# A two-image vision tower: head value weights multiplied with the output weight on chip

## The chip, the cores and the metric

The kernel runs on one NeuronCore of a Trainium2 chip. Its engines are TensorE (PE; its weight loads, which overlap matmuls, are shown apart as PEld), VectorE (DVE), ScalarE (ACT), GpSimd (POOL) and SyncE (SP), which here only issues DMAs. They share an on-chip memory (SBUF) and eight accumulation banks (PSUM) of 128 partitions x 512 fp32 values; TensorE writes into the banks, and DVE or ACT evicts them. The metric is the time of one execution on the device in microseconds, lower is better; a row of a profile is one profiled execution.

## The reference

Two images are cut into 256 patches each and embedded (width 128). Then come two transformer layers with linear attention, a final norm and a head to width 192, and after that a second linear attention block and a gated feed-forward block. The change lies in the attention of the two layers:

```python
for i in range(ln1_g.shape[0]):                       # 2 layers
    y = _ln(x, ln1_g[i], ln1_b[i])                    # x: 2 x 256 x 128
    q, k, v = jnp.split(y @ qkv_w[i], 3, axis=-1)     # 8 heads of 64 each
    ...
    q = jax.nn.softmax(q, axis=-1) * scale
    k = jax.nn.softmax(k, axis=-2)
    ctx = jnp.einsum('bhnd,bhne->bhde', k, v)
    att = jnp.einsum('bhnd,bhde->bhne', q, ctx)
    ...
    x = x + att @ out_w[i] + out_b[i]
    y = _ln(x, ln2_g[i], ln2_b[i])
    x = x + gelu(y @ ff1_w[i] + ff1_b[i]) @ ff2_w[i] + ff2_b[i]
```

## The kernel before

Everything is fp32, or split into a high and a low part in fp32r where q, k and the first feed-forward matmul are made. A **step** s is one layer of one image: steps 0 and 1 are layer 0 of images 0 and 1, steps 2 and 3 are layer 1. Within a step the 256 tokens are two tiles of 128, and the 8 heads are four pairs (`PAIRS`), since a pair has 2 x 64 = 128 rows.

The order of the work is written out by hand, one instruction list for each engine; the engines meet only in semaphores. An engine works its list in order, so an instruction that waits holds all behind it. On TensorE the list mixes the steps: while step 0's attention goes on, step 1's k and q are made, and so on.

The values v are never made. For a step the list does this:

- `keys_of_y` (L375) gives y-transposed times the softmaxed keys: 128 x 512 for all heads, in one bank. DVE evicts its first half to `ykey`, then ACT the second.
- `context` (L382) multiplies it with the value weights, pair by pair (four matmuls of 128x128, two in each half). Of each 128x128 product only the two 64x64 blocks on the diagonal are the contexts of heads.
- `context_block` copies them, scaled, into the block-diagonal tile `ctxbd`: DVE the upper left blocks (L1004), ACT the lower right ones (L1533). The rest of `ctxbd` is zero from a memset at the start.
- `context_out` (L388) multiplies it with the output weight (four matmuls of 128x128), and ACT scales the four results by the keys' inverse sums into `cw` (`context_scaled`, L1536).
- `turn_q` (L370) transposes the normalised q, `qn`, which GpSimd makes (L1805) from q and DVE's inverse sums `rqsum` (L994); `attend` (L394) multiplies it with `cw`, and DVE adds the result to x (L1008). Then come DVE's moments, rstd on GpSimd (L1787), xn on DVE (L947), the transposition L328 and the feed-forward matmuls L401, L408 and L413.

```python
def context(s, half):
    for p in (2 * half, 2 * half + 1):
        at = 2 * INNER + p * P
        mm = nc.tensor.matmul(CTX_BANK[s][:, p * P:(p + 1) * P], qkvw[s // IMAGES][:, at:at + P],
                              ykey[:, p * P:(p + 1) * P], start=True, stop=True)
```

SyncE issues all 23 loads at the start, in a fixed order. The last seven are layer 0's value weights (`v0`), the small `aout`, `rest1` (layer 1's output and feed-forward weights, 768 KB), `qkv1`, `proj`, `fc` and `rest0` (the same of layer 0). TensorE waits for `rest0` ahead of `context_out(0)`.

Of the kernel before, what the change touches and what calls it, by code (L numbers as in the profile page):

```python
# [8 lines left out]
ALU = mybir.AluOpType  # L9
# [3 lines left out]
P = 128  # L13
# [44 lines left out]
def build(nc, small, convb, norm_rows0, norm_rows1, embed0, patches1, qkv_w, rest_w, rows, mix, fc_w, proj_w,  # L58
          head_w, aqkv_w, aout_w, out):
    with ExitStack() as ctx:  # L60
# [63 lines left out]
        def bias_row(name, n=0, width=D):  # L124
# [30 lines left out]
        ctxbd = sb("ctxbd", [P, PAIRS, P])  # L155
# [39 lines left out]
        CTX_BANK = [bank[7], bank[2], bank[0], bank[6]]  # L195
        CW_BANK = [bank[2], bank[6], bank[3], bank[3]]
# [22 lines left out]
        centred3, centred_last, coefficients_ready, context3_done, context3_ready, context_block_ready_act = (  # L219
            sem(n) for n in ("centred3", "centred_last", "coefficients_ready", "context3_done", "context3_ready", "context_block_ready_act",))  # L220
        context_block_ready_dve, context_done, context_out_done, context_scaled_ready, conv_done, denominator3_ready = (
            sem(n) for n in ("context_block_ready_dve", "context_done", "context_out_done", "context_scaled_ready", "conv_done", "denominator3_ready",))
# [36 lines left out]
        def _(sp):  # L259
# [46 lines left out]
        def _(pe):  # L306
# [71 lines left out]
            def context(s, half):  # L378
# [164 lines left out]
            pe.wait_ge(consts_set, 15)  # L543
# [37 lines left out]
            pe.wait_ge(keys_of_y_ready_dve, 1)  # L581
            pe.wait_ge(loaded["v0"], 16)
            context(0, 0).then_inc(context_done, 1)
# [6 lines left out]
            pe.wait_ge(keys_of_y_ready_act, 1)  # L590
            context(0, 1).then_inc(context_done, 1)
            k_high(1, 3)
            k_low(1, 3).then_inc(k_done, 1)
            q_high(1, 0)
# [3 lines left out]
            pe.wait_ge(context_block_ready_act, 1)  # L598
            pe.wait_ge(context_block_ready_dve, 1)
            pe.wait_ge(loaded["rest0"], 16)  # L600
            context_out(0).then_inc(context_out_done, 1)
# [20 lines left out]
            pe.wait_ge(keys_of_y_ready_dve, 2)  # L622
            context(1, 0).then_inc(context_done, 1)
            pe.wait_ge(keys_of_y_ready_act, 2)
            context(1, 1).then_inc(context_done, 1)
            pe.wait_ge(q_normalised, 3)
            turn_q(1, 0).then_inc(q_turned, 1)
            pe.wait_ge(context_block_ready_dve, 2)
            pe.wait_ge(context_block_ready_act, 2)
            context_out(1).then_inc(context_out_done, 1)  # L630
# [32 lines left out]
            ff2(0, 3).then_inc(ff2_done, 1)  # L663
            pe.wait_ge(x_new, 2)
# [65 lines left out]
            pe.wait_ge(keys_of_y_ready_dve, 3)  # L730
            context(2, 0).then_inc(context_done, 1)
            pe.wait_ge(q_normalised, 5)
            turn_q(2, 0).then_inc(q_turned, 1)
            q_low(3, 1).then_inc(q_done, 1)
            pe.wait_ge(keys_of_y_ready_act, 3)
            context(2, 1).then_inc(context_done, 1)
            pe.wait_ge(k_tokens_dve, 4)
            keys_of_y(3, 0).then_inc(keys_of_y_done, 1)
            pe.wait_ge(context_block_ready_dve, 3)
            pe.wait_ge(context_block_ready_act, 3)  # L740
            context_out(2).then_inc(context_out_done, 1)
# [8 lines left out]
            pe.wait_ge(keys_of_y_ready_dve, 4)  # L750
            context(3, 0).then_inc(context_done, 1)
# [4 lines left out]
            pe.wait_ge(keys_of_y_ready_act, 4)  # L756
            context(3, 1).then_inc(context_done, 1)
            pe.wait_ge(q_normalised, 7)
            turn_q(3, 0).then_inc(q_turned, 1)
            pe.wait_ge(context_block_ready_dve, 4)  # L760
            pe.wait_ge(context_block_ready_act, 4)
            context_out(3).then_inc(context_out_done, 1)
# [163 lines left out]
        def _(dve):  # L926
# [75 lines left out]
            def context_block(s):  # L1002
                src = CTX_BANK[s][0:DH, :].rearrange("p (c d) -> p c d", c=PAIRS)
                return nc.vector.tensor_scalar(ctxbd[0:DH, :, 0:DH], src[:, :, 0:DH], DH ** -0.5, None, ALU.mult)  # L1004
# [159 lines left out]
            dve.wait_ge(context_done, 2)  # L1164
            context_block(0).then_inc(context_block_ready_dve, 1)
            dve.wait_ge(k_done, 8)
            k_max(1, 1).then_inc(k_max_ready, 1)
# [808 lines left out]
```

## Time and profile before

| | us |
|---|---|
| median of 3 runs | 131.50 |
| lowest, highest | 131.13, 131.67 |
| the profiled execution | 131.33 |
| its span, first to last instruction | 129.5 |
| TensorE busy | 118.7 |
| VectorE, ScalarE, GpSimd busy | 76.2, 64.3, 48.7 |

Busy time says how much an engine did, not whether the end waited for it. For this the chain that ended last is read: from the last instruction back to what released it, or to the instruction ahead of it on its engine. A wait is shown in the timeline in brackets, as the idle time before an instruction and its releaser. A pass of a matmul is one MATMUL record; its end is modelled, and neighbours overlap, so the distance between starts tells more than a duration.

### The profile page before, as it was taken

How to read it: one execution, taken by the hardware profiler on the slowest of the kernel's cores; microseconds unless marked ns; L12 is line 12 of the kernel's file. 1: busy time of each engine (PE TensorE's matmuls, PEld its weight loads, DVE VectorE, ACT ScalarE, POOL GpSimd, SP SyncE). 2: the span in 40 equal slices, each digit the busy share in tenths (PEclk: the TensorE clock that was granted, in tenths of full speed). 3: DMA queues.
4: the chain of work that ended last, by engine and by line, in shares of the span. 5: the costliest groups of instructions: out<-in, count | busy, mean ns of one | idle time of the engine just before them, and what ended most of it. 6: DMA issues, size and time to landing. Idle time of an engine off the chain costs nothing.

```text
span 129.5 us, 2185 instructions
## 1 busy us (share of the span) xinstructions
PE 118.7 (92%) x820; PEld 103.5 (80%) x820; DVE 76.2 (59%) x239; ACT 64.3 (50%) x153; POOL 48.7 (38%) x60
## 2 busy tenths in 40 slices
PE   6999959999999999898999999669889988999991
PEld 6999958986987889796876989658578777998991
DVE  6000284897677945669999876347678478065002
ACT  3000153835397395467773649733772835423520
POOL 0000024034797575416759356086409123022000
PEclk9999999999999999999999999999999999999999
DMA  4999899999100000000000000000000000000101
GB/s 109 364 424 418 244 432 384 339 416 407 74 0 0 0 3 0 5 0 0 0 0 0 5 0 3 0 0 0 8 0 0 0 0 0 5 0 0 61 0 61
DMA packets 3884, 12.18 MB, mean 94 GB/s; under 512 B 441, under 2 KB 1817, under 8 KB 3618
## 3 DMA queue, kind: packets, MB, share of 16 engines
q1 hardware_dynamic: 3874, 12.05, 24.8%
q8 instruction: 6, 0.10, 0.3%
q14 instruction: 4, 0.03, 0.1%
HBM read 11.65 MB, written 0.39 MB: 93 GB/s over the span
## 4 chain that ended last, share of the span: by engine, by line
PE 65%; DVE 9%; DMA 9%; ACT 8%; SPq 3%; issue 3%; POOL 2%; DVEq 0%; ACTq 0%; POOLq 0%
DMA norm_rows_sb<-in_norm_rows 9%; PE bank L499 6%; PE bank L375 5%; PE bank L394 5%; PE bank L413 4%; PE bank L319 4%; PE bank L388 3%; PE bank L382 3%; PE bank L340 3%; PE bank L352 3%; SPq L261 3%; PE bank L365 3%; PE bank L485 2%; PE bank L401 2%; PE bank L370 2%
## 5 line engine op out<-in xcount | busy, mean ns | idle before, releaser
L1787 POOL TENSOR_TENSOR rstd<-mv,minus_half 128x2 f32<-128x2 f32 x14 | 10.0, 714 | 39.5 <-DVE mv L934 39.1
L1805 POOL TENSOR_TENSOR qn<-q,rqsum 128x512 f32<-128x512 f32 x8 | 8.3, 1044 | 12.7 <-DVE rqsum L994 12.7
L1566 ACT ACTIVATE patches_sb<-bank,fcb 128x256 f32<-128x256 f32 x12 | 5.1, 471 | 10.5 <-PE bank L496 10.5
L1525 ACT ACTIVATE kexp<-bank,nkmax 128x256 f32<-128x256 f32 x16 | 7.4, 470 | 5.7 <-DVE nkmax L974 5.7
L413 PE MATMUL bank<-restw,hid 128*128 128x128 f32 x64 | 8.8, 281 | 1.0 <-ACT hid L1540 1.0
L394 PEld LDWEIGHTS bank<-cw,qT 128*128 128x128 f32 x64 | 8.1, 191 | 1.7 <-issue 1.0
L499 PE MATMUL bank<-projw,patches_sb 128*128 128x192 f32 x48 | 9.4, 331 | 0.0
L394 PE MATMUL bank<-cw,qT 128*128 128x128 f32 x64 | 9.0, 285 | 0.1
L413 PEld LDWEIGHTS bank<-restw,hid 128*128 128x128 f32 x64 | 7.8, 191 | 1.6 <-ACT hid L1540 1.4
L319 PE MATMUL bank<-embed_sb 128*128 128x128 f32 x64 | 8.5, 288 | 0.0
L319 PEld LDWEIGHTS bank<-embed_sb 128*128 128x128 f32 x64 | 8.1, 200 | 0.3 <-DMA embed_sb<-in_embed 0.2
L1515 ACT ACTIVATE x<-bank 128x128 f32<-128x128 f32 x4 | 1.1, 282 | 14.3 <-DVE stats L928 14.3
L499 PEld LDWEIGHTS bank<-projw,patches_sb 128*128 128x128 f32 x48 | 7.6, 189 | 0.5 <-ACT patches_sb L1566 0.4
L319 PE MATMUL bank<-embed_sb,patches_sb 128*128 128x128 f32 x64 | 8.0, 278 | 0.0
L375 PE MATMUL bank<-ktok,y 128*128 128x512 f32 x16 | 8.0, 600 | 0.0
L1540 ACT ACTIVATE hid<-bank,small_sb 128x256 f32<-128x256 f32 x16 | 6.5, 473 | 2.9 <-PE bank L408 2.9
L319 PEld LDWEIGHTS bank<-embed_sb,patches_sb 128*128 128x128 f32 x64 | 7.5, 192 | 0.2 <-DMA patches_sb<-in_patches 0.2
L974 DVE TENSOR_REDUCE nkmax<-bank 128x2 f32<-128x512 f32 x8 | 5.5, 686 | 3.3 <-PE bank L359 3.2
L928 DVE BATCH_NORM_STATS2 stats<-bank 128x6 f32<-128x128 f32 x4 | 1.1, 271 | 10.4 <-PE bank L324 10.4
L1536 ACT ACTIVATE cw<-bank,rksum 128x128 f32<-128x128 f32 x16 | 4.8, 368 | 4.2 <-PE bank L388 4.1
L1797 POOL TENSOR_TENSOR xb<-x,rows_sb 128x256 f32<-128x256 f32 x8 | 5.9, 732 | 1.6 <-DVE y L943 0.9
L408 PE MATMUL bank<-yT_lo,ff1w_hi 128*128 128x256 f32 x16 | 5.2, 325 | 0.9 <-POOL yT_lo L1790 0.9
(168 smaller groups left out, 341.4 us busy)
## 6 DMA issues: line engine op xcount, KB each, us to landing
embed_sb<-in_embed SPq DMA_DIRECT2D x3, 768.0 KB, 6.9
patches_sb<-in_patches SPq DMA_DIRECT2D x2, 1024.0 KB, 12.5
restw<-in_rest_w SPq DMA_DIRECT2D x2, 768.0 KB, 16.7
qkvw<-in_qkv_w SPq DMA_DIRECT2D x3, 256.0 KB, 11.7
qkvw<-in_qkv_w SPq DMA_DIRECT2D x1, 768.0 KB, 16.5
fcw<-in_fc_w SPq DMA_DIRECT2D x1, 768.0 KB, 18.4
embed_sb<-in_embed SPq DMA_DIRECT2D x1, 576.0 KB, 4.1
aqkvw<-in_aqkv_w SPq DMA_DIRECT2D x1, 576.0 KB, 12.8
```

The lines of the kernel that those rows point to most:

```text
L319: mm = nc.tensor.matmul(CONV_BANK[i][t][:, 0:D], left, embed_sb[:, c, 0:D], start=(c == 0), stop=False)
L375: return nc.tensor.matmul(YK_BANK[s][:], y[s % IMAGES][:, t, :], ktok[:, t, :], start=(t == 0), stop=(t == TILES - 1))
L394: mm = nc.tensor.matmul(ATT_BANK[s][t][:, 0:D], qT[:, t, c * P:(c + 1) * P], cw[:, c, :], start=(c == 0), stop=(c == PAIRS - 1))
L408: return nc.tensor.matmul(FF1_BANK[s][c // 2][:, (c % 2) * TOKENS:(c % 2 + 1) * TOKENS], ff1w_parts[l][0][:, c * P:(c + 1) * P], yT_lo[i][ ...
L413: mm = nc.tensor.matmul(FF2_BANK[s][t][:, 0:D], hid[:, c, t * P:(t + 1) * P], ff2w(s // IMAGES, c), start=(c == 0), stop=(c == FC - 1))
L499: return nc.tensor.matmul(PROJ3_BANK[i][t][:, 0:E], hid3[i][:, c, t * P:(t + 1) * P], projw[:, c, :], start=(c == 0), stop=(c == HC - 1))
L974: return nc.vector.tensor_reduce(nkmax[i][:, 2 * b:2 * b + 2], K_BANK[s][b][:].rearrange("p (c t) -> p c t", c=2), AX_X, ALU.max, negate=True)
L1525: return nc.scalar.activation(kexp[:, c, :], K_BANK[s][c // 2][:, (c % 2) * TOKENS:(c % 2 + 1) * TOKENS], ACT.Exp, bias=nkmax[i][:, c:c + ...
L1540: return nc.scalar.activation(hid[:, c, :], FF1_BANK[s][c // 2][:, (c % 2) * TOKENS:(c % 2 + 1) * TOKENS], ACT.Gelu, bias=col("ff1_b", s / ...
L1787: return nc.gpsimd.tensor_tensor(rstd[i][:], mv[i][:, :, 1], minus_half[:], ALU.pow)
L1797: return nc.gpsimd.tensor_tensor(xb[i][:], x[i][:], row.unsqueeze(1).to_broadcast([P, TILES, D]), ALU.add)
L1805: return nc.gpsimd.tensor_tensor(qn[:, t, :].rearrange("p (h d) -> p h d", h=HEADS), q[:, t, :].rearrange("p (h d) -> p h d", h=HEADS), rq ...
```

## The change

Instead of making each head's context and multiplying it with the output weight, the kernel multiplies the value weights with the output weight once for each layer (`value_out`, into `vout`, 8 heads x 128x128), and `ykey` with that in each step.

- `value_out(l)` is 8 matmuls, one for a head, with 64 rows of contraction. The host now hands over the value weights transposed, so that an even head of a pair lies in partitions 0 to 63 and an odd one in 64 to 127. Even and odd heads go to different banks. DVE evicts one bank (even heads, 128x512), ACT the other.
- `context_out(s, half)` is now 4 matmuls a half, one for a head, each with 64 output partitions: 0 to 63 for the even, 64 to 127 for the odd head. It reads `ykey` directly.
- `context`, `context_block`, `ctxbd` and its memset are gone. `vout` lies in a part of the second image's patches, which are no longer needed by then.
- `value_out(0)` stands behind step 1's k matmuls, `value_out(1)` between step 0's and step 1's feed-forward parts.
- `rest0` is loaded right behind `v0`, then `qkv1`, `rest1`, `fc`, `proj`, `aout`.
- Step 2's `context_out` writes bank 7 instead of bank 3.

```diff
+            load(restw[0][:], rest_w[0], "rest0")
+            load(qkvw[1][:], qkv_w[1], "qkv1")
+            load(restw[1][:], rest_w[1], "rest1")
+            load(fcw[:], fc_w, "fc")
+            load(projw[:], proj_w, "proj")
             load(aoutw[:], aout_w, "aout")
-            load(restw[1][:], rest_w[1], "rest1")
-            load(qkvw[1][:], qkv_w[1], "qkv1")
-            load(projw[:], proj_w, "proj")
-            load(fcw[:], fc_w, "fc")
-            load(restw[0][:], rest_w[0], "rest0")
...
+            def value_out(l):
+                for p in range(PAIRS):
+                    for odd in range(2):
+                        rows = slice(odd * DH, (odd + 1) * DH)
+                        at = 2 * INNER + p * P
+                        mm = nc.tensor.matmul(VOUT_BANK[l][odd][:, p * D:(p + 1) * D], qkvw[l][rows, at:at + P],
+                                              outw(l, p)[rows, :], start=True, stop=True)
+                return mm
+
+            def context_out(s, half):
                 for p in (2 * half, 2 * half + 1):
-                    at = 2 * INNER + p * P
-                    mm = nc.tensor.matmul(CTX_BANK[s][:, p * P:(p + 1) * P], qkvw[s // IMAGES][:, at:at + P],
-                                          ykey[:, p * P:(p + 1) * P], start=True, stop=True)
-                return mm
-
-            def context_out(s):
-                for p in range(PAIRS):
-                    mm = nc.tensor.matmul(CW_BANK[s][:, p * D:(p + 1) * D], ctxbd[:, p, :], outw(s // IMAGES, p),
-                                          start=True, stop=True)
+                    for odd in range(2):
+                        n = 2 * p + odd
+                        mm = nc.tensor.matmul(CW_BANK[s][odd * DH:(odd + 1) * DH, p * D:(p + 1) * D],
+                                              ykey[:, n * DH:(n + 1) * DH], vout[s // IMAGES][:, n, :],
+                                              start=True, stop=True)
                 return mm
...
             ff2(0, 3).then_inc(ff2_done, 1)
+            pe.wait_ge(loaded["rest1"], 16)
+            value_out(1).then_inc(value_out_done, 1)
             pe.wait_ge(x_new, 2)
...
             k_max(1, 1).then_inc(k_max_ready, 1)
+            dve.wait_ge(value_out_done, 1)
+            value_out_even(0).then_inc(value_out_ready_dve, 1)
...
             k_exp(1, 2).then_inc(k_exp_ready, 1)
+            act.wait_ge(value_out_done, 1)
+            value_out_odd(0).then_inc(value_out_ready_act, 1)
             k_exp(1, 3).then_inc(k_exp_ready, 1)
```

The order on TensorE in step 0, from the second half of `context` to `context_out(0)`. L352 and L359 make k, L340 and L346 q of step 1. Before:

```order
L382 MATMUL bank7<-ykey,qkvw0 128x128 x2
L352 MATMUL bank1<-yT_hi1,qkw0_hi 128x256
L352 MATMUL bank1<-yT_hi1,qkw0_lo 128x256
L359 MATMUL bank1<-yT_lo1,qkw0_hi 128x256
L340 MATMUL bank4<-qkw0_hi,yT_hi1 128x512
L340 MATMUL bank4<-qkw0_lo,yT_hi1 128x512
L346 MATMUL bank4<-qkw0_hi,yT_lo1 128x512
L340 MATMUL bank3<-qkw0_hi,yT_hi1 128x512
L340 MATMUL bank3<-qkw0_lo,yT_hi1 128x512
L346 MATMUL bank3<-qkw0_hi,yT_lo1 128x512
L388 MATMUL bank2<-restw0,ctxbd 128x128 x4
```

After, from the last matmul of k through the last two of `value_out(0)`'s eight (L385); the lines of q are now L341 and L347, `context_out` is L393, and `vout` shows as a part of `patches1_sb`:

```order
L385 MATMUL bank2<-restw0,qkvw0 128x128
L385 MATMUL bank7<-restw0,qkvw0 128x128
L341 MATMUL bank4<-qkw0_hi,yT_hi1 128x512
L341 MATMUL bank4<-qkw0_lo,yT_hi1 128x512
L347 MATMUL bank4<-qkw0_hi,yT_lo1 128x512
L341 MATMUL bank3<-qkw0_hi,yT_hi1 128x512
L341 MATMUL bank3<-qkw0_lo,yT_hi1 128x512
L347 MATMUL bank3<-qkw0_hi,yT_lo1 128x512
L393 MATMUL bank2<-patches1_sb,ykey 64x128 x8
```

The two halves of `context` have gone from among k's matmuls, and `value_out(0)` stands behind the last of these, ahead of q.

The order on TensorE in steps 2 and 3, from step 3's key transpositions (L365) to `context_out(3)`. L370 is `turn_q`, L375 `keys_of_y(3)`, L394 `attend(2)`. Before:

```order
L382 MATMUL bank0<-ykey,qkvw1 128x128 x2
L370 MATMUL bank3<-small_sb,qn 128x128 x4
L346 MATMUL bank2<-qkw1_hi,yT_lo1 128x512
L382 MATMUL bank0<-ykey,qkvw1 128x128 x2
L375 MATMUL bank4<-ktok,y1 128x512
L388 MATMUL bank3<-restw1,ctxbd 128x128 x4
L375 MATMUL bank4<-ktok,y1 128x512
L370 MATMUL bank0<-small_sb,qn 128x128 x4
L394 MATMUL bank2<-cw,qT 128x128 x4
L382 MATMUL bank6<-ykey,qkvw1 128x128 x2
L394 MATMUL bank2<-cw,qT 128x128 x4
L382 MATMUL bank6<-ykey,qkvw1 128x128 x2
```

After (the same operations at L371, L347, L393, L376 and L400):

```order
L371 MATMUL bank3<-small_sb,qn 128x128 x4
L347 MATMUL bank2<-qkw1_hi,yT_lo1 128x512
L393 MATMUL bank7<-patches1_sb,ykey 64x128 x8
L376 MATMUL bank4<-ktok,y1 128x512 x2
L371 MATMUL bank0<-small_sb,qn 128x128 x4
L400 MATMUL bank2<-cw,qT 128x128 x8
L371 MATMUL bank7<-small_sb,qn 128x128 x4
L393 MATMUL bank3<-patches1_sb,ykey 64x128 x8
```

`context_out(2)` moved ahead of both halves of `keys_of_y(3)`, and nothing stands any more among the `attend` matmuls or ahead of `turn_q(3,0)`, the seventh row.

## Rows read from the trace of the kernel before

**Rows 1.** The page: busy time of the engines, and TensorE's granted clock in 40 slices.

```profile
PE 118.7 (92%) x820; PEld 103.5 (80%) x820; DVE 76.2 (59%) x239; ACT 64.3 (50%) x153; POOL 48.7 (38%) x60
...
PEclk9999999999999999999999999999999999999999
```

**Rows 2.** The page: the chain that ended last, shares of the span by engine.

```profile
PE 65%; DVE 9%; DMA 9%; ACT 8%; SPq 3%; issue 3%; POOL 2%; DVEq 0%; ACTq 0%; POOLq 0%
```

**Rows 3.** Groups by line and form: busy us, mean ns of one | idle us before.

```profile
L382 PEld LDWEIGHTS bank<-ykey,qkvw 128*128 128x128 f32 x32 | 4.1, 191 | 0.2 <-ACT ykey L1515 0.2
...
L463 PEld LDWEIGHTS bank<-v,embed_sb 128*96 128x96 f32 x16 | 1.5, 162 | 0.7 <-ACT v L1560 0.6
...
L1000 DVE COPY qT<-bank 128x512 f32<-128x512 f32 x4 | 2.7, 681 | 0.0
```

**Rows 4.** The chain in order of time, steps 0 and 1: start us, us, what.

```profile
33.07 0.45 PE bank L382 x4
...
35.12 0.47 PE bank L340 x2
...
36.52 1.09 PE bank L388 x8
...
42.62 0.98 PE bank L382 x8
...
44.15 1.14 PE bank L388 x8
...
46.05 2.16 PE bank L394 x16
```

**Rows 5.** The same chain between the two feed-forward parts of layer 0.

```profile
52.23 0.50 DVE x L1012 x2
```

**Rows 6.** The same chain, steps 2 and 3.

```profile
67.34 0.44 PE bank L370 x4
...
68.01 0.56 PE bank L382 x4
...
69.43 0.89 PE bank L388 x8
...
71.62 1.17 PE bank L394 x8
...
74.77 0.60 PE bank L370 x4
75.38 1.10 PE bank L388 x8
```

**Rows 7.** Timeline of TensorE at changes of matmul shape: start us, us, engine, line.

```profile
30.82 0.39 PE L328 MATMUL bank<-small_sb,y 128*128 128x128 f32 x2
31.13 1.50 PE L426 MATMUL bank<-alpha_eseg,mix_sb 9*128 9x5 f32 x12
32.56 0.39 PE L352 MATMUL bank<-yT_hi,qkw_hi 128*128 128x256 f32 x1
...
98.02 0.27 PE L334 MATMUL bank<-small_sb,xn 128*64 128x128 f32 x1
98.12 0.27 PE L333 MATMUL bank<-small_sb,xn 128*128 128x128 f32 x1
```

**Rows 8.** Timeline of GpSimd and VectorE in steps 1 to 3, columns as in rows 7.

```profile
43.65 0.70 POOL L1787 TENSOR_TENSOR rstd<-mv,minus_half 128x2 f32<-128x2 f32 x1
...
44.76 0.57 DVE L947 TENSOR_SCALAR xn<-x,mv,rstd 128x128 f32<-128x128 f32 x2
...
65.96 1.05 POOL L1805 TENSOR_TENSOR qn<-q,rqsum 128x512 f32<-128x512 f32 x1 [1.95 <-DVE rqsum L994]
...
73.62 2.04 POOL L1805 TENSOR_TENSOR qn<-q,rqsum 128x512 f32<-128x512 f32 x2 [2.02 <-DVE rqsum L994]
```

**Rows 9.** A DMA issue in SyncE's timeline, and its line among the page's DMA issues.

```profile
16.85 1.91 SPq L261 DMA_DIRECT2D restw<-in_rest_w  x1
...
restw<-in_rest_w SPq DMA_DIRECT2D x2, 768.0 KB, 16.7
```

More of the change, by code:

```diff
@@ L154, in build @@
         ykey = sb("ykey", [P, INNER])
-        ctxbd = sb("ctxbd", [P, PAIRS, P])
+        vout = [patches1_sb[:, 4 * l:4 * (l + 1), :].rearrange("p c t -> p (c t)").rearrange("p (h d) -> p h d", h=HEADS)
+                for l in range(LAYERS)]
         cw = sb("cw", [P, PAIRS, D])
@@ L589, in _ @@
             k_low(1, 2).then_inc(k_done, 1)
-            pe.wait_ge(keys_of_y_ready_act, 1)
-            context(0, 1).then_inc(context_done, 1)
             k_high(1, 3)
             k_low(1, 3).then_inc(k_done, 1)
+            pe.wait_ge(loaded["v0"], 16)
+            pe.wait_ge(loaded["rest0"], 16)
+            value_out(0).then_inc(value_out_done, 1)
+            pe.wait_ge(keys_of_y_ready_dve, 1)
+            pe.wait_ge(keys_of_y_ready_act, 1)
             q_high(1, 0)
@@ L597, in _ @@
             q_low(1, 1).then_inc(q_done, 1)
[L598 to L601, printed above, removed]
+            pe.wait_ge(value_out_ready_dve, 1)
+            pe.wait_ge(value_out_ready_act, 1)
+            context_out(0, 0)
+            context_out(0, 1).then_inc(context_out_done, 1)
             pe.wait_ge(q_normalised, 2)
@@ L621, in _ @@
             attend(0, 1, 1).then_inc(attention_done, 1)
[L622 to L625, printed above, removed]
             pe.wait_ge(q_normalised, 3)
             turn_q(1, 0).then_inc(q_turned, 1)
-            pe.wait_ge(context_block_ready_dve, 2)
-            pe.wait_ge(context_block_ready_act, 2)
-            context_out(1).then_inc(context_out_done, 1)
+            pe.wait_ge(keys_of_y_ready_dve, 2)
+            context_out(1, 0)
+            pe.wait_ge(keys_of_y_ready_act, 2)
+            context_out(1, 1).then_inc(context_out_done, 1)
             pe.wait_ge(q_normalised, 4)
@@ L734, in _ @@
             q_low(3, 1).then_inc(q_done, 1)
+            pe.wait_ge(value_out_ready_dve, 2)
+            pe.wait_ge(value_out_ready_act, 2)
+            pe.wait_ge(keys_of_y_ready_dve, 3)
+            context_out(2, 0)
             pe.wait_ge(keys_of_y_ready_act, 3)
-            context(2, 1).then_inc(context_done, 1)
+            context_out(2, 1).then_inc(context_out_done, 1)
             pe.wait_ge(k_tokens_dve, 4)
             keys_of_y(3, 0).then_inc(keys_of_y_done, 1)
-            pe.wait_ge(context_block_ready_dve, 3)
-            pe.wait_ge(context_block_ready_act, 3)
-            context_out(2).then_inc(context_out_done, 1)
             keys_of_y(3, 1).then_inc(keys_of_y_done, 1)
@@ L755, in _ @@
             attend(2, 1, 1).then_inc(attention_done, 1)
-            pe.wait_ge(keys_of_y_ready_act, 4)
-            context(3, 1).then_inc(context_done, 1)
             pe.wait_ge(q_normalised, 7)
             turn_q(3, 0).then_inc(q_turned, 1)
-            pe.wait_ge(context_block_ready_dve, 4)
-            pe.wait_ge(context_block_ready_act, 4)
-            context_out(3).then_inc(context_out_done, 1)
+            pe.wait_ge(keys_of_y_ready_dve, 4)
+            context_out(3, 0)
+            pe.wait_ge(keys_of_y_ready_act, 4)
+            context_out(3, 1).then_inc(context_out_done, 1)
             pe.wait_ge(loaded["head"], 16)
@@ L1000, in evict, with value_out_even @@
                 return nc.vector.tensor_copy(dst, src)
-            def context_block(s):
-                src = CTX_BANK[s][0:DH, :].rearrange("p (c d) -> p c d", c=PAIRS)
-                return nc.vector.tensor_scalar(ctxbd[0:DH, :, 0:DH], src[:, :, 0:DH], DH ** -0.5, None, ALU.mult)
+            def value_out_even(l):
+                return nc.vector.tensor_scalar(vout[l][:, 0::2, :],
+                                               VOUT_BANK[l][0][:].rearrange("p (c d) -> p c d", c=PAIRS),
+                                               DH ** -0.5, None, ALU.mult)
             def add_attention(s, t):
@@ L1302, in _ @@
             evict(qT[:, 0, :], QT_BANK[2][0][:])
-            dve.wait_ge(context_done, 6)
-            context_block(2).then_inc(context_block_ready_dve, 1)
+            dve.wait_ge(q_done, 7)
             q_max(3, 0).then_inc(q_max_ready, 1)
+            dve.wait_ge(q_done, 8)
             q_max(3, 1).then_inc(q_max_ready, 1)
@@ L1328, in _ @@
             add_attention(2, 1).then_inc(x_mid, 1)
-            dve.wait_ge(context_done, 8)
-            context_block(3).then_inc(context_block_ready_dve, 1)
             dve.wait_ge(x_mid, 6)
@@ L1529, in q_exp, with value_out_odd @@
                 return nc.scalar.activation(q[:, t, :], q[:, t, :], ACT.Exp)
-            def context_block(s):
-                src = CTX_BANK[s][DH:P, :].rearrange("p (c d) -> p c d", c=PAIRS)
-                return nc.scalar.activation(ctxbd[DH:P, :, DH:P], src[:, :, DH:P], ACT.Copy, scale=DH ** -0.5)
+            def value_out_odd(l):
+                return nc.scalar.activation(vout[l][:, 1::2, :],
+                                            VOUT_BANK[l][1][:].rearrange("p (c d) -> p c d", c=PAIRS),
+                                            ACT.Copy, scale=DH ** -0.5)
             def context_scaled(s, c):
@@ L1630, in _ @@
             evict(ff1w_parts[1][0][:], ff1w(1))
-            act.wait_ge(context_done, 4)
-            context_block(1).then_inc(context_block_ready_act, 1)
             act.wait_ge(k_inverse_ready, 2)
```

46 lines of the change are left out of this document (16 added, 30 removed).

## Prediction, made before the changed kernel was run

> **What bounds the kernel now.** [...] The chain that ended last lies on PE for 65% of its length, and on VectorE (DVE) and ScalarE (ACT) for 9% and 8% [rows 2]. So the second view is that chain in order of time, in the stretches of the attention steps (a step is one layer of one image, numbered 0 to 3): it runs through `context` (L382) and `context_out` (L388) in all four of them [rows 4, 6]. A microsecond more or less of PE work there goes into the end, unless PE then waits for somebody else. The third view, the timeline, shows who that would be.
>
> **The price of PE work.** [...] Two matmuls of 128x128 take 0.45 us, 0.11 us a pass [rows 4]. With nearly no columns moved (128x5) twelve passes still follow each other at (1.50 - 0.28)/11 = 0.111 us, if one lasts 0.28 [rows 7], so a 128-column weight load alone sets 0.11. Such a load lasts 191 ns and a 96-column one 162 [rows 3]: 0.9 ns a column, so 16 loads of 64 columns should take some 0.9 us (an estimate).
>
> The change has 8 half matmuls where there were 4 and 4: per step `context_out` in 16 passes (price c), per layer `value_out` in 16 passes (price v). Neighbours lie on different halves of the array: other columns and output partitions in `context_out`, other rows and banks in `value_out`. No row shows two matmuls on two halves, so both prices have two ends. One after another: 16 x 0.11 = 1.76. Side by side: the two passes of one matmul need the same half, but its second pass can run with the next one's first, so 16 passes take 9 slots, 0.99 us; the 16 shorter loads fit in. The nearest whole rows are at the upper end, but none of them has a neighbour that leaves it half of the array. I take the low end for both, since a pair shares neither cells nor output; that is the boldest choice here.
>
> To it comes a gap when the array's split changes. Two whole passes take 0.39, so one lasts 0.28 (0.39 less a step of 0.11) and starts 0.17 before its predecessor ends [rows 7]. The nine-row matmuls of L426 start at 31.13, only 0.08 before the last whole pass ends (30.82 + 0.39): 0.09 lost. They end at 31.13 + 1.50 = 32.63; the one pass behind them is recorded for 0.39 from 32.56, so it runs from 32.67: 0.21 lost. A visit costs 0.3 [rows 7]. The 64-column transpositions of L334 stand 0.10 us from whole ones and show no gap [rows 7]. I take 0.3, from the row with a matmul rather than a transposition: c = v = 1.29. [...]
>
> **Step 0.** Removed: twice 0.45, and 1.09 with 0.2 of waiting for `ctxbd` in it, 1.99 us [rows 4]. Added: v + c = 2.58. Net +0.59. The wait for the evicted product is covered: behind `value_out(0)` PE has the q matmuls, which took from 35.12 to 36.52, and the two 128x512 evictions, one on DVE and one on ACT, last about 0.69 each [rows 3, 4]. Queued behind them are `q_max(1,0)` and `k_exp(1,3)`; PE wants the latter only for the transposition after next. `rest0` is needed at about 34.2, when the two `context` halves are gone. Issued last, at 16.85, with 16.7 us to landing, it came at about 33.6 [rows 9]; five issues earlier it is no wait. What it passes was not waited for late; nothing for the DMAs.
>
> **Step 1.** Before, 42.62 to 45.29 (44.15 + 1.14) is 2.67 us: `context`, `turn_q` and a stop for `ctxbd`, `context_out` [rows 4]. After: 0.44 + c = 1.73, 0.94 less. But next is the `turn` of xn: its chain runs over GpSimd (rstd, 43.65 + 0.70) and DVE (two xn, 0.57) [rows 8] and can't be ready before 44.92; freeing DVE of `context_block` doesn't touch rstd. With its own 0.22 and the issue, the following attention starts at about 45.3 instead of 46.05 [rows 4]: -0.75.
>
> **`value_out(1)`.** It stands where PE waited 0.50 us for x [rows 5]: v - 0.50 = +0.79. Its evictions are covered: DVE has nothing until yT_lo, ACT may be 0.1 late for yT_hi.
>
> **Step 2.** Dropping `context(2,0)` gives nothing: the `turn_q` behind it (67.34) needs qn, which GpSimd ends at 65.96 + 1.05 = 67.01 [rows 6, 8], about when it is issued now; 0.05 at most. Dropping `context(2,1)` and the old `context_out` takes 0.56 + 0.89 [rows 6]. That makes c - 1.50. In `attend(2,0)`, 1.17 us instead of 0.89, 0.28 is waiting for the scaled context, which ACT then has earlier [rows 6]. Its end moves by c - 1.78 = -0.49.
>
> **Step 3.** `context(3,0)` and `context(3,1)` lie in the shade of another chain: the end of `attend(2,0)` at 72.79 starts DVE's x, sums and rqsum, then qn on GpSimd, 73.62 + 1.02 = 74.64, and only then can `turn_q(3,0)` go, in the chain at 74.77 [rows 6, 8]. With `context` gone PE is through `attend(2,1)` at 72.79 - 0.49 + 0.89 = 73.2 and stands until 74.3, 1.1 us. The path behind it took 1.71 (74.77 to 76.48) and takes 0.44 + c = 1.73. So `context_out(3)` ends 0.47 earlier, and with it ACT's row of cw, qT, yT and the activation table, for which PE waits next.
>
> Sum: 0.59 - 0.75 + 0.79 - 0.47 = +0.16 us. The profiled execution took 131.33 us (129.5 of span and 1.8 around it), 0.17 under the median of 131.50, from which I count: **131.7 us**. Eight small evictions become four of 128x512; none of either is on the chain but for the stops counted above.
>
> **The rivals.**
> (1) The halves run one after another. Nothing in the trace shows an overlap, and PE has 96 passes where there were 64. With the gap c = v = 2.06: step 0 +2.13, step 1 -0.17, `value_out(1)` +1.56, steps 2 and 3 (c - 1.78) + (c + 0.44 - 1.71) = +1.07: +4.6. Without the gap (1.76) +1.53, -0.47, +1.26, +0.47: +2.8. That is 134.3 to 136.1 us. The sum is zero at c = v = 1.26 and slower by more than can be told from 1.39 on, each 0.1 on both costing 0.5.
> (2) `context_out` overlaps, `value_out` not, since each of its 16 loads still has 128 columns at 0.111: v = 2.06, twice 0.77 more: +1.7, 133.2 us. For it: L426 is bound by exactly that. Against it: L426's loads all go to one strip of rows.
> (3) The halves overlap and the gap is absent, as in L334: c = v = 0.99. Step 0 -0.01, step 1 -0.75 (still bound by xn), `value_out(1)` +0.49, step 2 -0.79, step 3 another 0.99 + 0.44 - 1.71 = -0.28: -1.3 us, 130.2 us.
> (4) The change does nothing for the waits: those for `ctxbd` are replaced by one for xn and two for qn. That is already in the sum: they eat 0.2 in step 1, 0.4 in step 2 and 1.1 in step 3.
>
> **How the numbers follow.** My forecast 0.35, rival (1) 0.25, (2) 0.18, (3) 0.22. The forecast's own range is 131.1 to 132.4. The range from 130.0 to 135.5 us holds it, (2), (3) and the lower half of (1), and leaves out a little more than one in ten. A measurement of this kernel can tell about 0.5% (0.66 us) from no change. Faster by more than that: (3) and a little of the forecast, 0.28. Within it: most of the forecast, 0.26. Slower: (1), (2) and the forecast's upper edge, 0.46.
>
> **What would show it.** In the trace after: how long `context_out` takes in the chain, 1.0 to 1.3 us for me, 1.76 or more for rival (1); the same of `value_out`, near 1.0 or near 1.8 for (2); the idle time of the weight loads ahead of each and behind it, 0.1 and 0.2 for me, none for (3). In step 3 a wait of PE for qn of about 1.1 us ahead of `turn_q(3,0)`, and in step 1 one for xn, if the halves overlap; without them the sums of these steps are wrong. If TensorE's granted clock fell in such a wait, everything behind it would be dearer, and the sum void.

## The result and the profile after

The changed kernel takes **130.56 us** (median of 7 runs, 130.16 to 131.06) where the kernel before takes 131.65: ratio 0.992, 95% interval 0.989 to 0.995. Measured a second time it took 130.70 us beside 131.58, ratio 0.994 (0.990 to 0.997). So it is faster, by about 1 us. The prediction's 131.7 us is 1.1 too high and on the wrong side. Its wide range holds the time; the forecast's own range, from 131.1, doesn't.

The profiled execution took 130.16 us, with a span of 128.4; that of before took 131.33. On the page PE is busy for 1.4 us less [rows 1], although it has 32 more passes; the clock is full in all slices; the chain's share on PE falls from 65% to 60% and DVE's rises from 9% to 14% [rows 2]. The page:

```profile
PE 117.3 (91%) x852; PEld 101.4 (79%) x852; DVE 75.5 (59%) x236; ACT 63.8 (50%) x151; POOL 48.7 (38%) x60
...
PEclk9999999999999999999999999999999999999999
...
PE 60%; DVE 14%; DMA 9%; ACT 7%; POOL 4%; issue 3%; SPq 3%; DVEq 0%; POOLq 0%
```

The chain in order of time, as in [rows 4] (start us, us, what). `value_out` is L385, `context_out` L393, `turn_q` L371, `attend` L400, q of step 1 L341 and L347:

```profile
33.76 1.09 PE bank L385 x16
34.85 0.66 PE bank L341 x2
...
36.44 1.02 PE bank L393 x16
37.46 0.59 PE bank L371 x4
...
43.62 0.71 POOL rstd L1782
...
44.36 0.61 DVE xn L948 x2
...
45.01 0.44 PE bank L329 x2
45.45 1.79 PE bank L400 x16
```

A visit of `value_out` takes 1.09 us and one of `context_out` 1.02, for 16 passes each. The first work behind them takes longer than elsewhere: 0.66 instead of 0.47 [rows 4], and 0.59 instead of the 0.44 of four `turn_q` passes [rows 6]. In `attend(1)` 16 passes take 1.79, not 2.16 [rows 4].

TensorE's timeline at the same places (columns as in [rows 7]) shows how a visit lies between its neighbours, and the weight loads (PEld) of `context_out`:

```profile
33.48 0.28 PE L360 MATMUL bank<-yT_lo,qkw_hi 128*128 128x256 f32 x1
33.69 1.16 PE L385 MATMUL bank<-restw,qkvw 64*128 64x128 f32 x16
34.78 0.50 PE L341 MATMUL bank<-qkw_hi,yT_hi 128*128 128x512 f32 x1
...
36.37 1.09 PE L393 MATMUL bank<-patches_sb,ykey 128*64 128x128 f32 x16
...
36.37 0.85 PEld L393 LDWEIGHTS bank<-patches_sb,ykey 128*64 128x64 f32 x16 [0.36 <-issue]
```

The chain behind `value_out(1)`, the place of [rows 5], and then steps 2 and 3 as in [rows 6]:

```profile
51.34 1.09 PE bank L385 x16
52.44 0.43 PE bank L407 x2
52.87 0.12 PE bank L414
...
54.02 1.04 PE bank L419 x8
```

```profile
67.39 1.02 PE bank L393 x16
...
70.76 0.91 PE bank L400 x8
...
71.69 0.30 DVE x L1010
...
72.49 1.05 POOL qn L1800
...
73.59 0.66 PE bank L371 x4
74.25 1.02 PE bank L393 x16
```

The DVE x between the two feed-forward parts [rows 5] is gone from the chain, and in step 3 x and qn are in it. The timeline of the weight loads has PE's waits, with the idle time and its releaser in brackets. The first, second and fourth stand where the prediction said; the third, for x ahead of `attend(2,1)`, was not foreseen:

```profile
45.01 0.20 PEld L329 LDWEIGHTS bank<-small_sb,xn 128*128 128x128 f32 x2 [0.61 <-DVE xn L948]
...
66.50 0.42 PEld L371 LDWEIGHTS bank<-small_sb,qn 128*128 128x128 f32 x4 [0.40 <-POOL qn L1800]
...
72.04 0.97 PEld L400 LDWEIGHTS bank<-cw,qT 128*128 128x128 f32 x8 [0.57 <-DVE x L1010]
73.59 0.42 PEld L371 LDWEIGHTS bank<-small_sb,qn 128*128 128x128 f32 x4 [0.58 <-POOL qn L1800]
```

**Where the time came from.** Two profiled executions don't begin alike: the nine-row matmuls, the last work ahead of the first changed place, start at 31.20 us in the chain of before and at 30.75 in that of after. So I count both chains from there.

| place | before | after | moved |
|---|---|---|---|
| `turn_q(0,1)` ends | 6.86 | 7.30 | +0.44 |
| `attend(1)` starts | 14.85 | 14.70 | -0.15 |
| step 0's feed-forward starts | 17.02 | 16.49 | -0.53 |
| it ends (x or `value_out(1)` next) | 21.00 | 20.59 | -0.41 |
| step 1's second product starts | 23.38 | 23.27 | -0.11 |
| `attend(2,0)` ends | 41.59 | 40.92 | -0.67 |
| `context_out(3)` ends | 45.28 | 44.52 | -0.76 |
| step 2's second product starts | 50.84 | 50.18 | -0.66 |
| attention pool's output product starts | 71.21 | 70.49 | -0.72 |

By the traces the change itself is worth -0.72 us, where the sum said +0.16. Of the 1.17 us between the two profiled executions the other 0.45 lies ahead of the first changed place (see e4).

### The profile page after: what moved, and what is told of

Read it like the earlier page. It is cut to its first block, busy times and chain, and to the rows that moved or that the text cites. A ratio compares the mean times of both kernels' runs of the same rounds, so it can differ in the third digit from the quotient of the medians.

```text
span 128.4 us, 2242 instructions
## 1 busy us (share of the span) xinstructions
PE 117.3 (91%) x852; PEld 101.4 (79%) x852; DVE 75.5 (59%) x236; ACT 63.8 (50%) x151; POOL 48.7 (38%) x60
## 4 chain that ended last, share of the span: by engine, by line
PE 60%; DVE 14%; DMA 9%; ACT 7%; POOL 4%; issue 3%; SPq 3%; DVEq 0%; POOLq 0%
DMA norm_rows_sb<-in_norm_rows 9%; PE bank L505 6%; PE bank L376 4%; PE bank L419 4%; PE bank L400 4%; PE bank L320 3%; SPq L262 3%; PE bank L341 3%; PE bank L371 3%; PE bank L393 2%; PE bank L353 2%; PE bank L491 2%; PE bank L329 2%; PE bank L407 2%; POOL rstd L1782 2%
## 5 line engine op out<-in xcount | busy, mean ns | idle before, releaser
L400 PEld LDWEIGHTS bank<-cw,qT 128*128 128x128 f32 x64 | 7.8, 192 | 1.6 <-issue 1.0
L400 PE MATMUL bank<-cw,qT 128*128 128x128 f32 x64 | 8.4, 277 | 0.4 <-DVE x L1010 0.4
L376 PE MATMUL bank<-ktok,y 128*128 128x512 f32 x16 | 8.0, 612 | 0.0
L311 PE MATMUL bank<-ones 128*128 128x192 f32 x16 | 5.2, 487 | 1.1 <-DVE stats L1083 1.1
```

The source lines that it names most:

```text
L311: mm = nc.tensor.matmul(dst[:, 0:E], ones[:, 0:P], ones[:], start=True, stop=True)
L376: return nc.tensor.matmul(YK_BANK[s][:], y[s % IMAGES][:, t, :], ktok[:, t, :], start=(t == 0), stop=(t == TILES - 1))
L400: mm = nc.tensor.matmul(ATT_BANK[s][t][:, 0:D], qT[:, t, c * P:(c + 1) * P], cw[:, c, :], start=(c == 0), stop=(c == PAIRS - 1))
```

## Experiments

Times are medians, with the ratio to the kernel before in the same set of runs. The last column of the table counts, in each trace, from the start of the nine-row matmuls to that of the attention pool's output product (in TensorE's timeline, which gives 71.28 for before and 70.56 for after). It tells the kernels apart more finely than the times, which scatter by 0.3 to 0.7 us either way.

| kernel | us | ratio | interval | counted |
|---|---|---|---|---|
| a0_after | 130.70 | 0.9937 | 0.9904 to 0.9970 | 70.54 |
| e1_co_grouped | 132.62 | 1.0084 | 1.0047 to 1.012 | 72.13 |
| e2_vo_grouped | 131.95 | 1.0050 | 1.0027 to 1.0072 | 71.71 |
| e3_no_vout1 | 130.55 | 0.9915 | 0.9884 to 0.9946 | 70.32 |
| e4_before_loads | 131.26 | 0.9994 | 0.9966 to 1.0022 | 71.29 |
| e9_v1_uncovered | 131.84 | 1.0025 | 0.9994 to 1.0056 | 71.57 |
| e8_rqsum_first | 131.49 | 0.9988 | 0.9960 to 1.0016 | 71.16 |
| e7_head_first | 130.73 | 0.9947 | 0.9917 to 0.9976 | 70.50 |
| e11_more_visits | 131.35 | 0.9964 | 0.9937 to 0.9992 | 70.98 |
| e12_rqsum_only | 130.28 | 0.9885 | 0.9856 to 0.9914 | 70.30 |
| e13_rqsum_head | 130.95 | 0.9933 | 0.9908 to 0.9959 | 70.28 |
| e14_rqsum3_only | 130.22 | 0.9890 | 0.9850 to 0.9930 | 70.16 |

### Do the halves overlap?

> The changed kernel itself, as the neighbour to which the others of this group are compared. Both theories: 0.992 of the kernel before, about 130.5 us. Its trace also says whether the early shift of 0.36 us (the first normalisation's rows landed 11.18 us after their issue instead of 11.53) belongs to the change: if it is chance, this trace has another value; if the change causes it, 11.2 again.

> context_out does its four even heads (left half) and then its four odd ones, so only one neighbouring pair lies on two halves. If neighbours on different halves run side by side, 16 passes take 15 slots of 0.11 us instead of 9: +0.65 in steps 0, 2 and 3, about +0.2 in step 1, where TensorE waits for xn anyway: +2.1 us against the changed kernel, about 132.6 us, and context_out in the chain 1.7 us instead of 1.02. If the halves are cheap for another reason (their weight loads are shorter), the order doesn't matter: 130.5 us and 1.02.

```diff
-                for p in (2 * half, 2 * half + 1):
-                    for odd in range(2):
+                for odd in (half,):
+                    for p in range(PAIRS):
```

(and in steps 1 to 3 the wait for ACT's half of `ykey` stands ahead of the first half of `context_out`, which now needs all of `ykey`)

> The same for value_out: four even heads, then four odd ones. If row halves run side by side: 1.75 us a layer instead of 1.09, +0.65 in step 0 and +0.65 or a little less between the feed-forward parts: +1.2 us, about 131.7 us. If not: 130.5 us.

```diff
-                for p in range(PAIRS):
-                    for odd in range(2):
+                for odd in range(2):
+                    for p in range(PAIRS):
```

The same matmuls, but neighbours now want the same half of the array. The chain of e1, `context_out` in step 0, then step 1 up to `attend(1)`; the chain of e2, `value_out(0)` and `value_out(1)`; and TensorE's groups by line of e1 and of e2 (busy us, mean ns of one):

```profile
37.38 1.51 PE bank L393 x16
...
46.56 0.33 PE bank L329 x2
46.89 2.03 PE bank L400 x16
```

```profile
35.07 1.64 PE bank L385 x16
...
53.24 1.64 PE bank L385 x16
```

```profile
L393 PE MATMUL bank<-patches_sb,ykey 128*64 128x128 f32 x64 | 6.3, 278 | 0.0
```

```profile
L385 PE MATMUL bank<-restw,qkvw 64*128 64x128 f32 x32 | 3.4, 285 | 0.0
```

Grouped, `context_out` takes 1.51 us instead of 1.02 and `value_out` 1.64 instead of 1.09, and the kernels are 1.9 and 1.25 us slower than the changed one (1.59 and 1.17 in the counted stretch): enough to turn the gain into a loss. e1's moved wait is no cause of it: in step 2, where it shows most, the visit takes 1.55 instead of 1.51. So the halves overlap in both, and that is what the change lives on. Rival (1) and rival (2) are out.

e1 shows a second thing. Its steps 0 and 1 carry one more 0.49 each, but `attend(1)` starts only 0.49 later than in the changed kernel (15.19 from the nine-row matmuls, 14.70 there): the second 0.49 is swallowed by the wait for xn. Yet `attend(1)` then takes 2.03 instead of 1.79. ACT's cw runs beside it again, as before the change (more on this behind the experiments).

### Is `value_out(1)` covered, and by what?

> value_out(1) and its two evictions are left out, and layer 1 uses layer 0's product (so the second product of weights is not computed). It prices that visit. The prediction's term, 0.50 us of cover: -0.7 to -0.8 us, 129.8 us. The aligned traces, in which x and then yT_lo cover about 0.8 of its 1.1 us: -0.3 us, 130.2 us.

```diff
-            pe.wait_ge(loaded["rest1"], 16)
-            value_out(1).then_inc(value_out_done, 1)
```

(with its evictions, and with `vout[0]` in `context_out` of layer 1; layer 1's product isn't computed)

> The changed kernel with value_out(1) moved from the place ahead of step 1's feed-forward part, where TensorE waits for x, to behind the first half of that part's first product, where TensorE waits for nobody. The work is the same. The prediction's term: the cover is the wait for x alone, 0.50 us, so this kernel is 0.5 us slower than the changed one. My theory from the two traces: the cover is the wait for x (0.57) and that for the low half of yT behind it (0.2 to 0.4), so it is 0.8 to 1.0 us slower, some 131.5 us. If value_out(1) were free where it stood for another reason (its passes are recorded longer than they last), nothing would change.

```diff
-            pe.wait_ge(loaded["rest1"], 16)
-            value_out(1).then_inc(value_out_done, 1)
             pe.wait_ge(x_new, 2)
...
             ff1_low(1, 0).then_inc(ff1_done, 1)
+            pe.wait_ge(loaded["rest1"], 16)
+            value_out(1).then_inc(value_out_done, 1)
```

The chain of e3, without it, and of e9, with it moved:

```profile
51.83 0.50 DVE x L1010 x2
...
52.37 0.50 PE bank L407 x2
52.87 0.29 PE bank L414
```

```profile
52.03 0.50 DVE x L1014 x2
...
52.57 0.50 PE bank L407 x2
53.08 0.28 PE bank L414
53.36 1.09 PE bank L385 x16
```

Left out, it gives back 0.15 us of time and 0.22 of the counted stretch. Moved behind the first half of a product, where PE waits for nobody, it costs 1.03 more (1.1 in time). So of its 1.28 us (1.09 and the 0.19 behind it) about 1.0 is covered where it stands, not 0.50. The rows show by what. The wait for x is 0.57 with the issues around it. Once PE has stood, the first L407 and L414 take 0.50 and 0.28; behind `value_out(1)` they take 0.43, of which 0.19 is the gap, and 0.12. That is 0.42 more. In e3's timeline the first L407 behind the wait is recorded for 0.38 instead of the 0.28 of later ones, and the first L414 for 0.38 as well; L414's weight load starts at 52.77, 0.29 behind the load before it, where later ones lie 0.11 to 0.12 apart, since GpSimd's yT_lo ends only at 52.72. How the 0.42 divides between the wait itself and yT_lo isn't shown.

### The order of the loads, and the start

> The kernel before with the changed kernel's order of the six weight loads behind v0, and nothing else. My theory: the order of the loads is worth nothing by itself, since no engine waits for one of these weights in either trace: 131.5 us, ratio 0.998 to 1.002. Rival, that the 0.36 to 0.45 us by which the profiled execution of the changed kernel began its first transposition of y earlier comes from the other order of the transfers: then this kernel gains the same 0.4 us, ratio 0.997, and the arithmetic of the change has to explain 0.4 us less.

```diff
+            load(restw[0][:], rest_w[0], "rest0")
+            load(qkvw[1][:], qkv_w[1], "qkv1")
+            load(restw[1][:], rest_w[1], "rest1")
+            load(fcw[:], fc_w, "fc")
+            load(projw[:], proj_w, "proj")
             load(aoutw[:], aout_w, "aout")
-            load(restw[1][:], rest_w[1], "rest1")
-            load(qkvw[1][:], qkv_w[1], "qkv1")
-            load(projw[:], proj_w, "proj")
-            load(fcw[:], fc_w, "fc")
-            load(restw[0][:], rest_w[0], "rest0")
```

Ratio 0.9994, and the counted stretch is that of before to 0.01 us. Its nine-row matmuls start at 31.31 in the timeline, no earlier than before's 31.13. By time alone a gain of 0.4 us isn't excluded: the interval reaches down to 0.9966, and the medians lie 0.35 apart (131.26 and 131.61). The other traces say more. In the twelve of the changed kernel and its variants, all with the new order of the loads, the nine-row matmuls start between 30.68 (after) and 31.96 (e2), at 31.22 on average: no earlier than in before. The rows of the first normalisation land 11.18 us after their issue in after and 11.53 in before, as the expectation of a0 says, but 11.17 in e8 and 11.55 in e7, which issue the same loads. So the early start of the first profiled execution doesn't come with the change. What moves the start from one trace to the next stays open; no experiment here was made for it.

### What bounds step 3

> The changed kernel with two moves in step 3: on VectorE the reciprocal of q's sums of head group 0 stands ahead of add_attention(2,0), and on TensorE turn_q(3,0) stands between attend(2,0) and attend(2,1). My theory: what bounds step 3 after the change is the row of VectorE's x, then rqsum, then GpSimd's qn, and TensorE stands in two places for it (0.57 before attend(2,1), 0.58 before turn_q(3,0)). With rqsum ahead, qn is there about 1.5 us earlier and both waits go, in part: 0.7 to 1.1 us faster than the changed kernel, some 129.8 us. Rival: TensorE's own row bounds step 3 (the waits are records of transpositions that had to queue anyway): same time as the changed kernel, or slower by the 0.2 that add_attention comes later.

```diff
             attend(2, 0, 1).then_inc(attention_done, 1)
+            pe.wait_ge(q_normalised, 7)
+            turn_q(3, 0).then_inc(q_turned, 1)
...
             attend(2, 1, 1).then_inc(attention_done, 1)
-            pe.wait_ge(q_normalised, 7)
-            turn_q(3, 0).then_inc(q_turned, 1)
...
+            dve.wait_ge(q_sum_ready, 7)
+            q_inverse_sum(3, 0).then_inc(q_inverse_ready, 1)
             dve.wait_ge(attention_done, 10)
             add_attention(2, 0).then_inc(x_mid, 1)
             dve.wait_ge(x_mid, 5)
             moments(0, 0, x[0][:, 0, :]).then_inc(moments2_done, 1)
-            q_inverse_sum(3, 0).then_inc(q_inverse_ready, 1)
```

It was 0.8 us **slower** than the changed kernel, 0.62 in the counted stretch, against what I expected. TensorE's timeline of e8:

```profile
72.94 0.66 PE L371 MATMUL bank<-small_sb,qn 128*128 128x128 f32 x4 [1.03 <-POOL qn L1801]
73.43 1.06 PE L400 MATMUL bank<-cw,qT 128*128 128x128 f32 x8
```

qn did come 0.9 us earlier. But `attend(2,1)` now stood behind a wait of 1.03 in which it could have run, since x was through at 72.25. With it the second half of x, its statistics, rstd and xn were late, and xn went into the chain.

> The changed kernel with the small matmuls of head_offset set ahead of turn_q(3,0), into the 0.58 us in which TensorE waits for qn, instead of behind it. If that wait is real, the time of these matmuls is hidden: 0.2 to 0.4 us faster than the changed kernel. If TensorE's own row is the bound there, the order of the two makes no difference: within 0.1 us of the changed kernel.

```diff
+            pe.wait_ge(loaded["head"], 16)
+            head_offset()
             pe.wait_ge(q_normalised, 7)
             turn_q(3, 0).then_inc(q_turned, 1)
...
-            pe.wait_ge(loaded["head"], 16)
-            head_offset()
```

The same time as the changed kernel (0.04 less in the counted stretch): PE's row was 0.5 us shorter, but behind it the chain now ran over ACT's cw, qT and yT, which had been nearly as late.

> The changed kernel, TensorE's order untouched; on VectorE alone the reciprocal of q's sums of head group 0 stands ahead of add_attention(2,0) in step 3 and ahead of q_shift(2,1) in step 2. My theory: e8_rqsum_first lost because attend(2,1) stood behind turn_q(3,0) and its wait for qn, so that x, its statistics and xn of image 0 came 0.6 us later; the earlier reciprocal itself was right. Then here qn(3,0) is there at about 72.9 instead of 73.8, the wait of TensorE ahead of turn_q(3,0) shrinks from 0.58 to nearly nothing, rstd on GpSimd comes 0.2 earlier, and that ahead of turn_q(2,0) gives 0.2: 0.3 to 0.7 us faster than the changed kernel, 130.0 to 130.4 us. Rival: the row by x, statistics, rstd and xn bounds step 3 by itself, so that a shorter wait for qn gives nothing: same as the changed kernel, 130.7.

```diff
+            dve.wait_ge(q_sum_ready, 5)
+            q_inverse_sum(2, 0).then_inc(q_inverse_ready, 1)
             dve.wait_ge(q_max_ready, 6)
             q_shift(2, 1).then_inc(q_shifted, 1)
-            dve.wait_ge(q_sum_ready, 5)
-            q_inverse_sum(2, 0).then_inc(q_inverse_ready, 1)
```

(and e8's move on VectorE, without that on TensorE)

> As e12_rqsum_only, with the matmuls of head_offset set between attend(2,0) and attend(2,1), where TensorE waits 0.57 us for x. My theory: two thirds of their 0.5 us are hidden there and attend(2,1) starts 0.15 later: another 0.0 to 0.3 us faster than e12_rqsum_only, 129.8 to 130.3 us. Rival: the row from attend(2,1) by x and xn bounds the end of step 3, and the 0.15 is lost: 0.1 to 0.2 slower than e12_rqsum_only.

(e12 with `head_offset` between `attend(2,0)` and `attend(2,1)`)

> The changed kernel with one line moved: on VectorE in step 3 the reciprocal of q's sums of head group 0 stands ahead of add_attention(2,0). From the trace of e12_rqsum_only, counted from the start of the nine-row matmuls: its move in step 2 brought turn_q(2,0) 0.33 forward, but put q_shift(2,1) back, so that attend(2,0) took 1.30 instead of 0.91 and ended 0.13 later than in the changed kernel; its move in step 3 brought the end of context_out(3) 0.6 forward from there. My theory: with the move of step 3 alone the end of context_out(3) lies 0.6 ahead of the changed kernel's, the transposition of xn 0.4 (bound by rstd and xn), and the time is 0.3 to 0.4 us under the changed kernel's: 130.2 to 130.4. Rival: the move of step 2 was needed too: no more than 0.1 under the changed kernel.

(of e8's edit only the move on VectorE)

e12 is 0.24 us shorter than the changed kernel in the counted stretch, and 0.42 in time. Its chain and its timeline of the weight loads show what its move in step 2 cost: `attend(2,0)` takes 1.30 instead of 0.91 and stands 0.35 for DVE's q_shift of step 3, since q_shift now comes later and the following maxima and shifts with it.

```profile
71.22 1.30 PE bank L400 x8
...
71.22 1.10 PEld L400 LDWEIGHTS bank<-cw,qT 128*128 128x128 f32 x8 [0.35 <-DVE q L987]
```

e13, with `head_offset` in the wait for x besides, has the same counted stretch (70.28 and 70.30): xn bounds what follows. Its median is 0.67 higher, which the trace behind the nine-row matmuls doesn't show; its start was 0.3 later, and the rest is open.

e14, with the move in step 3 alone, is the shortest: 0.38 less than the changed kernel in the counted stretch, as expected, and 130.22 us. Its timelines of GpSimd and of TensorE:

```profile
72.03 1.04 POOL L1801 TENSOR_TENSOR qn<-q,rqsum 128x512 f32<-128x512 f32 x1 [0.52 <-DVE rqsum L995]
```

```profile
73.48 0.60 PE L371 MATMUL bank<-small_sb,qn 128*128 128x128 f32 x4
74.01 1.09 PE L393 MATMUL bank<-patches_sb,ykey 128*64 128x128 f32 x16
```

qn ends at 73.07 while `attend(2,1)` still runs, and `turn_q(3,0)` follows it without a wait. So in the changed kernel the row x, rqsum, qn bounds step 3, as the prediction had it, and a reciprocal of 0.19 us (0.12 where it stands in a chain) behind the wait for x costs 0.4. With a ratio of 0.989 (0.985 to 0.993) e14 beats the kernel before. Its median lies 0.3 to 0.5 us under the changed kernel's; the intervals overlap, so that by time alone this isn't certain, only by the trace.

### The gap at a change of the split

> The changed kernel with the first half of keys_of_y(3) between the two halves of context_out(2): the same matmuls, but TensorE is split and made whole again once more. By the gap as the chain shows it (the whole matmul behind a visit takes 0.15 to 0.19 longer than elsewhere, and the nine slots of a visit become two times five) the row is 0.25 to 0.35 longer, 0.2 to 0.3 us slower, as far as it isn't swallowed by the wait for qn behind it (then 0.0). [...] If there is no gap, 0.1.

```diff
             pe.wait_ge(keys_of_y_ready_act, 3)
-            context_out(2, 1).then_inc(context_out_done, 1)
             pe.wait_ge(k_tokens_dve, 4)
             keys_of_y(3, 0).then_inc(keys_of_y_done, 1)
+            context_out(2, 1).then_inc(context_out_done, 1)
```

The chain of e11:

```profile
67.87 0.59 PE bank L393 x8
68.46 1.06 PE bank L376 x2
69.52 0.59 PE bank L393 x8
70.10 1.05 PE bank L376 x2
```

The two halves take 1.18 instead of 1.02, and the four matmuls between and behind them 2.11 instead of 1.91. One more visit costs 0.36 here and 0.44 in the counted stretch (0.65 in time, with an interval wider than that). By the prediction's count of slots 0.11 of the 0.36 is a slot more (two times five instead of nine), which leaves 0.25 for the gap, against the 0.3 that L426 had shown. So the gap is real, and near that size.

## Why the prediction was wrong

**The prices were right, or nearly.** c = v = 1.29 was the boldest choice. Measured, with the longer first work behind a visit: c = 1.02 + 0.15 = 1.17, v = 1.09 + 0.19 = 1.28. That neighbours on different halves overlap, e1 and e2 show; that they do because "a pair shares neither cells nor output" is the prediction's reason, and only argued. The gap is in the trace too: the first work behind both visits of `value_out` (0.66 instead of 0.47, 0.43 instead of 0.24) and behind `context_out` of steps 0 and 2 (0.59 instead of 0.44, 1.91 instead of 1.72) takes 0.15 to 0.19 more than elsewhere. Why a change of the split costs this, no run shows. L334, which showed no gap, is a transposition, and no run here shows whether it splits the array at all. The upper end, 1.76, was too high: even grouped the half matmuls take 1.51 and 1.64, for there four passes of each half still run side by side (more on this in the last section).

**Steps 0 and 1 came out right together, in part by luck.** The sum said 0.59 - 0.75 = -0.16; the trace has 0.44 - 0.59 = -0.15. Step 0 is 0.15 cheaper than foreseen (c is 0.12 less), and step 1 gains 0.16 less, since xn and the `turn` behind it take longer than counted. The wait for xn itself is there, 0.61 of the weight loads.

**Missed: `attend(1)` gets shorter.** The step that failed is "the following attention starts at about 45.3 instead of 46.05: -0.75", which moved `attend(1)` as a block of 2.16. Of these 2.16 about 0.37 was waiting: its 16 passes ran beside ACT's four cw, which began at 45.38 in the kernel before, 0.67 ahead of `attend(1)`, and last 1.14 together. Now `context_out(1)` is through earlier, PE stands for xn all the same, and ACT starts 1.23 ahead of `attend(1)`, so that the last cw is there when it begins. Timelines of ACT, PEld and DVE in before, then of ACT and DVE in after:

```profile
45.38 1.14 ACT L1536 ACTIVATE cw<-bank,rksum 128x128 f32<-128x128 f32 x4 [1.37 <-PE bank L388]
...
46.05 1.97 PEld L394 LDWEIGHTS bank<-cw,qT 128*128 128x128 f32 x16 [0.36 <-ACT cw L1536]
...
47.32 0.29 DVE L1008 TENSOR_TENSOR x<-bank,xb 128x128 f32<-128x128 f32 x1 [0.80 <-PE bank L394]
```

```profile
44.22 1.14 ACT L1536 ACTIVATE cw<-bank,rksum 128x128 f32<-128x128 f32 x4 [1.05 <-DVE rksum L998]
...
46.38 0.29 DVE L1010 TENSOR_TENSOR x<-bank,xb 128x128 f32<-128x128 f32 x1 [0.35 <-PE bank L400]
```

DVE takes up x when the first of the two tiles is through, 1.27 behind the start of `attend(1)` in before and 0.93 in after: nearly all of the difference lies in the first tile, the one that meets cw unfinished. That is -0.38. e1 gives 0.24 of it back (2.03) by a longer `context_out` alone: there cw starts 0.81 ahead of `attend(1)`, and the first tile takes 1.13. A further 0.12 is given back right behind, in a wait for yT_lo, which GpSimd starts only 0.38 earlier (15.96 from the nine-row matmuls instead of 16.34) while `attend(1)` is through 0.53 earlier.

**Mis-sized: `value_out(1)`, +0.79 forecast, +0.30 measured.** "It stands where PE waited 0.50 us for x: v - 0.50" counted the wait that the chain names, and not what follows a wait: 0.42 in the next two lines of the chain, and 0.07 of issue around the wait. e3 and e9 bound it from both sides.

**Steps 2 and 3: -0.47 forecast, -0.55 at step 2's second product and -0.61 at the end.** With c = 1.17 its own formulas give -0.61 at the end of `attend(2,0)` and -0.71 at that of `context_out(3)`; the table has -0.56 and -0.65 for this stretch, and 0.10 is given back to xn and ACT's row behind it. The foreseen wait of 1.1 us for qn is there, but in two parts: 0.57 ahead of `attend(2,1)`, for x, and 0.58 ahead of `turn_q(3,0)`. The prediction had let `attend(2,1)` run through to 73.2, although it needs the bank that DVE's x reads. The end is the same, since qn is late by either.

Sum of the trace: -0.15 - 0.38 + 0.12 + 0.30 - 0.61 = -0.72. The forecast's +0.16 is 0.88 above that: 0.38 less 0.12 for `attend(1)`, 0.49 for `value_out(1)`, 0.14 for steps 2 and 3. None of it was in a rival. Rival (3), with 130.2 us, came near the time, but for a reason that isn't there, a missing gap.

The medians differ by 1.09 and 0.88 us in the two sets, the counted stretch by 0.72 and 0.74. This needs no further cause: 0.72 of 131.65 us is a ratio of 0.9945, which both intervals hold. The profiled executions differ by 1.17 and 0.96, and the remainders, 0.45 and 0.22, are just how much earlier the nine-row matmuls started; their start varies from trace to trace (see e4). That the change gains a few tenths more than 0.72 is neither shown nor excluded.

## What to carry to other kernels

When work is put into a wait, count as cover all that follows the wait until the engine is at its usual pace: here the first instructions behind it took 0.50 and 0.28 us where their like took 0.24 and 0.12, and 0.50 us of waiting hid 1.0 us of work. When an engine gets to a wait earlier but leaves it no earlier, look at what the others do meanwhile: the operation behind the wait may itself have been waiting for them, and gets shorter, as `attend(1)` did, from 2.16 to 1.79 us. And don't put an instruction that waits ahead of one that is ready: in e8 `attend(2,1)`, whose x was through at 72.25, began at 73.43, behind a `turn_q(3,0)` that waited for qn. e8 and e14 share the same move on VectorE, and lie 1.0 us apart in the trace by what stands behind a wait on TensorE.

## What the runs showed of the hardware that I had not expected

- Passes on one half of the array keep the distance of whole ones; what runs side by side are the two halves. The starts of the single MATMUL records show it. In the changed kernel's `context_out(0)` they come in pairs, 0.007 us apart. From pair to pair it is 0.160 once and then 0.109, so that the last of 16 records starts 0.822 behind the first. In `value_out(0)` it is 0.214, then 0.112, and 0.890 in all.
- Grouped, the records form two rows of eight, in each of which they lie 0.109 apart in e1 and 0.112 in e2 behind a first distance of 0.160 and 0.213. Whole passes lie as far apart: 0.109 in the changed kernel's `turn_q`, 0.112 in its `attend`. The second row begins 0.494 behind the visit's first record in e1 and 0.554 in e2, each time 0.006 behind the fifth of the first row, so that four passes of each row still have a partner. The last record starts at 1.310 and 1.437: twelve distances of 0.109 in e1, not the 15 slots that its expectation counted. That these rows are the two halves is read from their distances; the records don't name the half.
- The prediction's "a 128-column weight load alone sets 0.11" doesn't hold. The loads of `context_out` have 64 columns and are recorded for 0.137 us, where those of `context` had 128 and 0.191, yet the distance on one half is 0.109, only 0.003 less. What sets it, no run shows. The prediction multiplied its slope of 0.9 ns a column by 64, and left out what a load lasts beside that: from 191 ns for 128 columns the slope leads to 133. Its 0.9 us for 16 loads is still near the 0.85 that the row of a visit lasts, since neighbours overlap.
- The gap lies on both sides of a visit. Entering, `value_out(0)` starts 0.07 before its predecessor's end (33.48 + 0.28), where whole passes start 0.17 before [rows 7]: 0.10. Leaving, it is 0.15 to 0.19. A visit of 16 passes of `context_out` became 1.5 times as fast by the order alone, 1.51 (e1) to 1.02. Against 16 whole passes at 0.111, 1.78 us, it is 1.7 times as fast.
